# A graph network and an expert layer on one core: the last node tile's high and low parts joined into one matmul, preparation moved from VectorE to ScalarE, waits moved, branches reordered

## The diff under test

- The last source tile has 53 nodes, so its high part now sits in partitions 0 to 63 and its low part in 64 to 127 (the "twin"). The state's last columns are written twice, the counts of that tile are copied to the upper partitions by one transfer a turn, and one matmul stands for two there.
- ScalarE copies the transposed edge tables and half of the block limits, and normalises x (scale and shift), 12 tiles before and 13 after its first weight copies. VectorE did all of that.
- The last block of each slice is now found by VectorE in the second turn of the build; TensorE's early wait for it goes.
- ScalarE waits for the stored state at slice 56 instead of before slice 0.
- TensorE's program has the usual path first and the slow one behind it.
- GpSimd waits for the output transfers once at the end instead of after each expert, and starts those semaphores earlier with another small transfer.

```diff
+X_FIRST = 12
...
+TWIN = P // 2
+TWIN_COL = (NT - 1) * P
+assert TAIL <= TWIN
...
+            for w in range(TURNS):
+                c0, c1 = w * TURN_COLS, (w + 1) * TURN_COLS
+                sp.wait_ge(sem("stage_free"), GROUP // 2 * (w + 1))
+                sp.dma_start(adj[TWIN:P, NT - 1, c0:c1], adj[0:TWIN, NT - 1, c0:c1]).then_inc(sem("adj_twin"), 16)
...
+            for j in range(TT):
+                pool.dma_start(started[j:j + 1, :], eid[0:1, 0, :]).then_inc(sem(f"y_out{j}"), 16)
...
-            for j in range(TT):
-                pool.dma_start(started[j:j + 1, :].rearrange("a p -> p a"), valid[:], allow_slow_non_contiguous=True).then_inc(sem(f"y_out{j}"), 16)
...
-                for j in range(TT):
-                    pool.wait_ge(sem(f"y_out{j}"), pool.snap(pool.snap(done) * 16 + 16))
-                    pool.tensor_tensor(tock[:, e * TT + j:e * TT + j + 1], valid[:], valid[:], ALU.mult).then_inc(sem("expert_sent"), 1)
-            pool.wait_ge(sem("expert_sent"), NX * TT)
+            for j in range(TT):
+                pool.wait_ge(sem(f"y_out{j}"), pool.snap(pool.snap(done) * 16 + 16))
+                pool.tensor_tensor(tock[:, j:j + 1], valid[:], valid[:], ALU.mult).then_inc(sem("expert_sent"), 1)
+            pool.wait_ge(sem("expert_sent"), TT)
...
-            dve.wait_ge(sem("keys_t"), 1)
-
-            for i, table in ((0, key_t), (1, row_t)):
-                for h in range(2):
-                    last = v.tensor_copy(table[:, h * 2 * P:(h + 1) * 2 * P], bank[2 * i + h][:].rearrange("p (c two) -> p c two", two=2)[:, :, 0])
-            last.then_inc(sem("edge_table"), 1)
             dve.wait_ge(sem("lims_b"), 1)
-            for m in range(2):
-                for h in range(2):
-                    n = min(4, CG - 4 * h) * P
-                    last = v.tensor_copy(lim_b[:, m, h * 512:h * 512 + n], bank[4 + 2 * m + h][:, 0:n])
+            for h in range(2):
+                n = min(4, CG - 4 * h) * P
+                last = v.tensor_copy(lim_b[:, 0, h * 512:h * 512 + n], bank[4 + h][:, 0:n])
             link(last)
...
-                link(v.tensor_scalar(mask[:, 0:NB], lim_b[:, 0, 0:NB], small[:, 0:1], None, ALU.is_le))
-                link(v.scalar_tensor_tensor(mask[:, 0:NB], lim_b[:, 1, 0:NB], small[:, 1:2], mask[:, 0:NB], ALU.is_ge, ALU.mult))
-
-                link(v.scalar_tensor_tensor(e_f[2][:].rearrange("p g e -> p (g e)")[:, 0:NB], block_id[:, 0:NB], float(-NB), mask[:, 0:NB], ALU.add, ALU.mult))
+                link(v.tensor_scalar(mask[t][:, 0:NB], lim_b[:, 0, 0:NB], small[:, 0:1], None, ALU.is_le))
+                if t == 0:
+                    dve.wait_ge(sem("lim_high"), 1)
+                link(v.scalar_tensor_tensor(mask[t][:, 0:NB], lim_b[:, 1, 0:NB], small[:, 1:2], mask[t][:, 0:NB], ALU.is_ge, ALU.mult))
+
+                link(v.scalar_tensor_tensor(e_f[2][:].rearrange("p g e -> p (g e)")[:, 0:NB], block_id[:, 0:NB], float(-NB), mask[t][:, 0:NB], ALU.add, ALU.mult))
                 link(v.tensor_reduce(small[:, 2:3], e_f[2][:].rearrange("p g e -> p (g e)")[:, 0:NB], AX.X, ALU.min))
-                link(v.scalar_tensor_tensor(e_f[2][:].rearrange("p g e -> p (g e)")[:, 0:NB], block_id[:, 0:NB], 1.0, mask[:, 0:NB], ALU.add, ALU.mult))
-                link(v.tensor_reduce(bnd[:, t, 1:2], e_f[2][:].rearrange("p g e -> p (g e)")[:, 0:NB], AX.X, ALU.max))
                 link(v.tensor_scalar(bnd[:, t, 0:1], small[:, 2:3], float(NB), None, ALU.add))
-
-            link(v.tensor_copy(bound[:], bnd[:]))
-            link(v.tensor_scalar(bound[:, :, 1], bound[:, :, 1], 1, None, ALU.add))
-            v.tensor_scalar(bound[:], bound[:], 1, None, ALU.arith_shift_right).then_inc(sem("bound_col"), 1)
-
-            for t in range(SL_T):
-                link(v.scalar_tensor_tensor(more[:, t:t + 1], bnd[:, t, 1:2], float(-2 * SLOTS), bnd[:, t, 0:1], ALU.add, ALU.subtract))
...
+            dve.wait_ge(sem("rstd_ready"), 1)
+            v.scalar_tensor_tensor(shift[:], mv[:, :, 0], -1.0, rstd[:], ALU.mult, ALU.mult).then_inc(sem("shift_ready"), 1)
...
-            dve.wait_ge(sem("rstd_ready"), 1)
-            for t in range(NT):
-                v.tensor_scalar(xa[:, t, :], xa[:, t, :], mv[:, t, 0:1], rstd[:, t:t + 1], ALU.subtract, ALU.mult)\
-                 .then_inc(sem("x_norm"), 1)
...
+                if u == USES - 1:
+                    twin = r_hi[TWIN:P, NT - 1, :]
+                    v.scalar_tensor_tensor(twin, bank[4 + u % 4 if first else 2 + u % 2][TWIN:P, 0:D], 0.0, twin, ALU.max, ALU.subtract)\
+                     .then_inc(sem(again + "relu_lo"), 1)
+                    return
...
-                v.tensor_tensor(x_lo[:, :, c0:c0 + n], x_new[:, :, 0:n], x_hi[:, :, c0:c0 + n], ALU.subtract)\
-                 .then_inc(sem(again + "state_lo"), 1)
+                ins = v.tensor_tensor(x_lo[:, :, c0:c0 + n], x_new[:, :, 0:n], x_hi[:, :, c0:c0 + n], ALU.subtract)
+                if w == NW - 1:
+                    m = c0 + n - TWIN_COL
+                    ins = v.tensor_tensor(x_lo[:, :, TWIN_COL + TWIN:TWIN_COL + TWIN + m], x_new[:, :, n - m:n],
+                                          x_hi[:, :, TWIN_COL + TWIN:TWIN_COL + TWIN + m], ALU.subtract)
...
+            def last_block(t):
+                link(v.scalar_tensor_tensor(mask[t][:, 0:NB], block_id[:, 0:NB], 1.0, mask[t][:, 0:NB], ALU.add, ALU.mult))
+                link(v.tensor_reduce(bnd[:, t, 1:2], mask[t][:, 0:NB], AX.X, ALU.max))
+
+            def bounds():
+                link(v.tensor_copy(bound[:], bnd[:]))
+                link(v.tensor_scalar(bound[:, :, 1], bound[:, :, 1], 1, None, ALU.add))
+                v.tensor_scalar(bound[:], bound[:], 1, None, ALU.arith_shift_right).then_inc(sem("bound_col"), 1)
+                for t in range(SL_T):
+                    link(v.scalar_tensor_tensor(more[:, t:t + 1], bnd[:, t, 1:2], float(-2 * SLOTS), bnd[:, t, 0:1], ALU.add, ALU.subtract))
...
+                if w == 0 and b in (11, 12):
+                    last_block(b - 11)
+                if w == 0 and b == 13:
+                    bounds()
...
+            act.wait_ge(sem("keys_t"), 1)
+            for i, table in ((0, key_t), (1, row_t)):
+                for h in range(2):
+                    last = a.activation(table[:, h * 2 * P:(h + 1) * 2 * P], bank[2 * i + h][:].rearrange("p (c two) -> p c two", two=2)[:, :, 0], ACT.Copy)
+            last.then_inc(sem("edge_table"), 1)
+            act.wait_ge(sem("lims_b"), 1)
+            for h in range(2):
+                n = min(4, CG - 4 * h) * P
+                last = a.activation(lim_b[:, 1, h * 512:h * 512 + n], bank[6 + h][:, 0:n], ACT.Copy)
+            last.then_inc(sem("lim_high"), 1)
+
+            def normalise(t):
+                a.activation(xa[:, t, :], xa[:, t, :], ACT.Identity, bias=shift[:, t:t + 1], scale=rstd[:, t:t + 1]).then_inc(sem("x_norm"), 1)
+
+            act.wait_ge(sem("shift_ready"), 1)
+            for t in range(X_FIRST):
+                normalise(t)
...
+            for t in range(X_FIRST, NT):
+                normalise(t)
...
-                a.activation(x_hi[:, :, c0:c0 + n], x_new[:, :, 0:n], ACT.Copy).then_inc(sem(again + "state_hi"), 1)
+                ins = a.activation(x_hi[:, :, c0:c0 + n], x_new[:, :, 0:n], ACT.Copy)
+                if w == NW - 1:
+                    m = c0 + n - TWIN_COL
+                    ins = a.activation(x_hi[:, :, TWIN_COL + TWIN:TWIN_COL + TWIN + m], x_new[:, :, n - m:n], ACT.Copy)
+                ins.then_inc(sem(again + "state_hi"), 1)
...
-            act.wait_ge(sem("x_kept"), 32)
             for g in range(NSL):
+                if g == 2 * GROUP:
+                    act.wait_ge(sem("x_kept"), 32)
...
-            pe.wait_ge(sem("bound_col"), 1)
...
                 for q in range(q0, q1):
+                    if fused and q == NT - 1:
+                        pe.wait_ge(sem("adj_twin"), 16 * (w + 1))
                     counts = [planes[:, i, q, 0:n] for i in range(2)] if exact else [adj[:, q, c0:c0 + n]]
-                    todo = [(r, c) for c in counts for r in (r_hi, r_lo)]
+                    todo = [(r, c) for c in counts for r in ((r_hi, r_lo) if q < NT - 1 else (r_hi,))]
                     for i, (r, c) in enumerate(todo):
...
             slow = read_slow_flag(pe)
-            with pe.If(slow > 0):
+            def redo_first():
...
-            with pe.If(slow > 0):
-                all_steps(True)
             with pe.If(slow < 1):
                 all_steps(False)
+            with pe.If(slow > 0):
+                redo_first()
+                all_steps(True)
 
```

More of the change, by code:

```diff
@@ L173, in gnn_ffn @@
         lim_b = eb("lim_b", [P, 2, CG * P], F32)
+        picked = eb("picked", [P, CG, NSL * SLOTS], F32)
         block_id = eb("block_id", [P, CG * P], F32)
[L175 to L178, removed]
+        mask = [eb(f"mask{t}", [P, CG * P], F32) for t in range(SL_T)]
+        edge_end = used[0]
         edge_scope.close()
```

(53 more changed lines are left out.)

## The computation

```python
x = x + gnn(layernorm(x), ...)              # x: 3125 nodes x 256
x = x + ffn(layernorm(x)[None], ...)[0]     # 8 experts, top 2, hidden 512

def gnn(node_feats, W1, b1, W2, b2, W_ih, b_ih, W_hh, b_hh, src, dst):   # 53125 edges
    for _ in range(6):
        h = maximum(node_feats @ W1.T + b1, 0.0) @ W2.T + b2
        msg = segment_sum(h[src], dst, num_segments=n_nodes)
        gx = msg @ W_ih.T + b_ih
        gh = node_feats @ W_hh.T + b_hh
        r, z = sigmoid(xr + hr), sigmoid(xz + hz)    # thirds of gx and gh
        n = tanh(xn + r * hn)
        node_feats = (1.0 - z) * n + z * node_feats
    return node_feats
```

## The kernel as it stood

| | |
|---|---|
| median of 3 runs | 2002.0 us (2000.97 to 2004.73) |
| the profiled execution's own time | 2001.93 us |
| its span in the profile | 2000.2 us |
| mean granted TensorE clock | 0.966 |
| TensorE (PE) matmul busy | 1841.4 us, 92% |
| VectorE (DVE) busy | 1103.0 us, 55% |
| ScalarE (ACT) busy | 607.9 us, 30% |
| GpSimd (POOL) busy | 335.6 us, 17% |
| busy in 25 to 50 us | PE 4.07, DVE 22.10, ACT 0.00 |
| busy in 50 to 75 us | PE 17.73, DVE 24.45, ACT 3.53 |
| busy in 250 to 500 us | PE 245.47, DVE 192.47, ACT 109.74 |
| busy in 900 to 1200 us | PE 298.40, DVE 132.78, ACT 73.64 |
| busy in 1850 to 1900 us | PE 49.90, DVE 36.82, POOL 30.93 |

### One profiled run, no edit

How to read it: one execution, slowest core, us unless ns; L and a number is a source line. 1 busy time by engine, 2 the same in 40 slices (tenths; PEclk the granted TensorE clock), 3 DMA queues, 4 the chain that set the end, 5 groups by cost and what they waited for, 6 DMA issues and landing times.

```text
span 2000.2 us, 30299 instructions
## 1 busy us (share of the span) xinstructions
PE 1841.4 (92%) x10800; PEld 1104.3 (55%) x10801; DVE 1103.0 (55%) x2616; ACT 607.9 (30%) x1248; POOL 335.6 (17%) x454
## 2 busy tenths in 40 slices
PE   2769999999899999999999999999999999829996
PEld 1535555556444575445744457444574456629996
DVE  6868888875254552444623446244552556636775
ACT  0134444443211232122421224122241112206664
POOL 1001111110355610000000000000000023234665
PEclk8779999999999999999999999999999999959998
DMA  8940000000443400000000000000000011563543
GB/s 255 336 153 1 1 1 1 1 1 1 140 136 133 132 33 2 1 0 1 1 1 1 1 1 2 1 1 1 1 1 1 11 43 54 208 243 68 92 72 54
DMA packets 73945, 109.44 MB, mean 55 GB/s; under 512 B 11775, under 2 KB 64810, under 8 KB 72517
## 3 DMA queue, kind: packets, MB, share of 16 engines
q1 hardware_dynamic: 50526, 49.36, 7.9%
q0 software_dynamic: 18368, 38.09, 7.7%
q10 hardware_dynamic: 4902, 20.01, 2.5%
HBM read 43.59 MB, written 65.05 MB: 54 GB/s over the span
## 4 chain that ended last, share of the span: by engine, by line
PE 70%; issue 14%; POOL 7%; DVE 5%; ACT 1%; DMA 1%; SPq 1%; POOLq 0%; ACTq 0%; DVEq 0%
PE bank L1552 36%; PE bank L1576 25%; PE bank L1529 4%; PE bank L1602 4%; POOL out L581 3%; POOL slot_in L558 2%; POOL tick L580 1%; DMA x_kept<-x_lo 1%; DVE hot_key L871 1%; ACT stage L1248 1%; DVE st L665 0%; DVE xa L720 0%; POOL rstd L550 0%; PE bank L1481 0%; PE bank L1451 0%
## 5 line engine op out<-in xcount | busy, mean ns | idle before, releaser
L1552 PE MATMUL bank<-adj,r_hi 128*128 128x512 fp8e4 (+4 forms) x2100 | 731.9, 352 | 0.0
L1552 PE MATMUL bank<-adj,r_lo 128*128 128x512 fp8e4 (+4 forms) x2100 | 731.8, 352 | 0.0
L1552 PEld LDWEIGHTS bank<-adj,r_hi 128*128 128x128 f16 x2100 | 205.6, 98 | 188.2 <-issue 1.4
L1552 PEld LDWEIGHTS bank<-adj,r_lo 128*128 128x128 f16 x2100 | 205.6, 98 | 187.0 <-issue 1.1
L772 DVE SCALAR_TENSOR_TENSOR m_lo<-bank,msg_unit,m_hi 128x512 f16<-128x512 f32 (+4 forms) x84 | 57.2, 682 | 299.5 <-ACT m_hi L1182 299.4
L1576 PE MATMUL bank<-x_hi,wht_hi 128*128 128x512 f16 (+4 forms) x504 | 177.3, 352 | 0.8 <-DVE m_lo L772 0.5
L1576 PE MATMUL bank<-m_hi,wct_lo 128*128 128x512 f16 (+4 forms) x504 | 177.3, 352 | 0.0
L1576 PE MATMUL bank<-m_hi,wct_hi 128*128 128x512 f16 (+4 forms) x504 | 177.3, 352 | 0.0
L1576 PE MATMUL bank<-m_lo,wct_hi 128*128 128x512 f16 (+4 forms) x504 | 177.3, 352 | 0.0
L1576 PE MATMUL bank<-x_lo,wht_hi 128*128 128x512 f16 (+4 forms) x504 | 177.3, 352 | 0.0
L1576 PE MATMUL bank<-x_hi,wht_lo 128*128 128x512 f16 (+4 forms) x504 | 177.3, 352 | 0.0
(11 more groups left out here) (292 smaller groups left out, 2906.3 us busy)
## 6 DMA issues: line engine op xcount, KB each, us to landing
slot_in<-fill_rows SPq DMA_DIRECT2D x2, 13520.0 KB, 68.7
ffn_scratch<-pair POOLq DMA_DIRECT2D x32, 512.0 KB, 3.2
ffn_w<-ffn_scratch ACTq DMA_DIRECT2D x8, 2048.0 KB, 15.6
x_rows<-in_L_ffn_W POOLq DMA_DIRECT2D x32, 256.0 KB, 4.0
slot_x<-slot_in SPq DMA_DIRECT2D x30, 260.0 KB, 3.2
xa<-in_x SPq DMA_DIRECT2D x1, 3072.0 KB
x<-in_x ACTq DMA_DIRECT2D x1, 3072.0 KB
out<-x SPq DMA_DIRECT2D x4, 512.0 KB
```

The costliest lines, as they stand in the source:

```text
L1552: last = mm(bank[f][:, 0:n], r[:, q, f * P:(f + 1) * P], c, start=q == 0 and i == 0, stop=q == NT - 1 and i == len(todo) - 1)
```

## Expected

VectorE's small operations were taken to bound the kernel up to the first slice, TensorE from the build on. Terms 9 + 16.8 + 15.8 + 1 - 4 = 38.6 us gave 1963 us, between 1950 and 1976.

## Timing with the edit

The kernel now needs 1.8% less time.

The changed kernel takes 1966.5 us (median of four runs, 1964.6 to 1967.8) against 2002.3 us before: a ratio of 0.9819, 95% interval 0.9802 to 0.9836, or 35.8 us faster. The profiled execution spans 1964.5 us against 2000.2.

The account below looks back on a forecast made before the run.

Parts of the forecast that it names:

- preparation, to the start of the first slice's sums: Before the first slice: over 12 us leave VectorE, but ScalarE must do the 25 tiles itself, so 9 us gained.
- wait for the stored state, to the first eviction: Before the build: moving ScalarE's wait to slice 56 removes 16.8 us, since the transfer then has two turns to finish.
- joined last tile, build and steps: Message matmuls: one of 50 goes in each of 14 groups a step, 2.6 us a step, 15.8 over six.
- order of TensorE's branches: Branch costs part of 6.11 us of issue; far jump now behind the last step on the tail's path: 1 us gained.
- second turn of the build and step ends: Last blocks on VectorE, first twin transfer behind the bounds in SyncE's queue, two more step-end operations: 4 us lost together.
- expert stage: Expert waits: TensorE is full there, 49.9 of 50 us busy, so nothing gained.

## Review

### Why the prediction was right

The change made the kernel 35.8 us faster, 2002.3 to 1966.5, where 39 were forecast. Two parts made it. ScalarE no longer waits for the stored state before the first eviction: with that wait put back alone the kernel took 1985.7 us, 19.2 more (21 more when each is set against the kernel before as timed beside it). And the last tile's two matmuls are one: with that done alone in the kernel before it took 1985.0 us, 15.3 less than the 2000.3 beside it. What is left nearly cancels. The first slice's earlier sums (2.4 us that are not already in the 19.2) and the earlier expert tiles (5.5) stand against a loss of 7.0 us in the first two turns of the build. Point by point, by the profiles:

| stretch | forecast, us | measured, us |
|---|---|---|
| preparation, to the start of the first slice's sums | -9 | -4.75 |
| wait for the stored state, to the first eviction | -16.8 | -16.7 |
| joined last tile, build and steps | -15.8 | -15.3, alone |
| order of TensorE's branches | -1 | about 0 |
| second turn of the build and step ends | +4 | +6.5 in that turn, +7.0 in the first two |
| scatters to the first expert tile | not seen | -5.5 |
| expert stage | 0 | +0.6 |

- **The stored state.** The forecast took the distance from the first slice's sums (107.5 us) to the eviction (124.28) and counted all of it. That was right: ScalarE now evicts as soon as the sums are there (from the end of the sums 16.8 us before, 0.03 now), and the build behind it has the same turns with and without the wait. What the forecast did not say is that the two gains depend on each other: with the wait put back alone the sums still start 5.6 us earlier than in the kernel before, but the first eviction comes only 2.4 earlier.
- **The joined tile.** 14 matmuls a step at 0.216 us for 512 columns, on an engine busy 298 of 300 us, made 2.6 us a step; with the joined tile alone, the second step fell by 1.7 us and the third to the last by 2.4 to 3.2. The Trainium skill, "TensorE: Matmul & The Clock Gate", section "Wait — 56ns, not 53.3ns?", gives 215.7 ns from start to start for 512 columns at the full clock; the 50 matmuls in 10.81 us before agree.
- **The preparation was mis-sized.** Forecast were 9 us, since VectorE lost 12. The first slice came 4.75 us earlier in this pair (101.6 against 106.4); in the five other profiles with the new preparation it came at 99.5 to 101.2, and in the other one with the old at 108.5, so the gain is some 5 to 9 us and about 7 on average. The chain shows what took VectorE's place, though no run takes the preparation apart. GpSimd's power for the deviations, 4.37 us, had run beside VectorE's small operations (58.1 to 62.5 us, with the normalising at 67.4) and now holds ScalarE up; and ScalarE takes 12.4 us for the 25 tiles where VectorE took 8.07.
- **The term against the change was mis-sized too.** The last blocks on VectorE, the first copy of the counts behind the bounds, and the step ends were put at 4 us together. The second turn of the build alone grew by 6.5 us (43.5 to 50.0), the first two by 7.0 (77.7 to 84.7). Both causes had been named. With the first copy issued ahead of the bounds the two turns took 81.0 us, so the copy was 3.7 of it; the other 3.3 fit VectorE's operations, for which TensorE then waited, but no run takes those out. The sum left out the clock: behind TensorE's 4.0 us stop for the copy it was granted at 0.72 over 10 us. The step ends cost nothing that a run shows.
- **The branch.** The small number was right by luck, for its reason was wrong. The forecast was that a far jump at the end would return the gain. Behind the last step nothing shows: TensorE idles 4.74 us there before and after, until VectorE's rows. Instead the 6.1 us of issue went and came back inside the second step: TensorE, early, met a bias fill that ScalarE could not do while it issued loads for 10 us, and stood 7.07 us. With the old order put back alone the kernel took 1964.8 us, 35.1 faster than the kernel before and so the same; with the loads issued from SyncE and the new order, 1956.8 us, 43.5 faster, and step two fell from 251.2 to 242.2.
- **The scatters were not seen.** The forecast took the expert waits for worthless, which the expert stage's +0.6 us bears out, but passed over the small start transfers. With these put back in their old form and place alone the kernel took 1969.8 us, 30.1 faster than the kernel before instead of 35.8, and the load of the first expert tile came 9.7 instead of 5.1 us after the last scatter.

The two large terms were right in mechanism and size. That the total came within 3.5 us as well is luck: the preparation and the second turn fell short by about 7 us, the branch by 1, and the scatters gave 5.5 that nobody had counted.

### What to carry to other kernels

A wait that stands last before a stage was worth its whole distance to the next wait here, and a row of the chain gave it; a gain ahead of such a wait is mostly lost in it until the wait goes. A gain on an engine in the middle of a stage is worth only what the next engine's program leaves, so look at what that engine does just then, its issuing of loads included. Work that is moved later takes its followers in a queue with it: a transfer that an engine will wait for should not stand in a queue behind the wait for that work. Tiny transfers put behind others in the same queue can belong to the path of whoever waits for those: here two of 0.5 KB behind the scatters cost 4.6 us.

### What the runs showed of the hardware

- Issuing six loads kept ScalarE for 10.3 us (498.8 to 509.1), 5.35 of them for one of 53 KB right behind one of 3072 KB (which of the two set that time, no run shows). Moving the issues to SyncE took 9 us from the second step. The Trainium skill, "DMA: Bandwidth & Descriptors", section "Issuing engines are not separate DMA queues", says that starting transfers from several engines saves only the time to initiate them, "usually small relative to the DMA itself"; the trace agrees that the transfers themselves gained nothing (the DMA share of the stretch is 1.02 and 0.99), but here the time to initiate was not small to the engine that waited.
- A branch over the untaken bodies stopped TensorE for 6.1, 6.4 and 6.6 us in the three kernels that were profiled with it (the kernel before, the same with the joined tile, and the changed kernel with the old order), and for nothing when the taken body came first. The Trainium skill, "Runtime: NRT & Kernel Launch", section "Instruction fetch mechanics", says that a taken branch to a place outside what was fetched ahead has to wait for a fetch; the runs agree, and the page has no figure. In the kernel before the instruction queue moved three packets, 0.05 MB, between 504 and 511.5 us, around the stop; in the changed kernel it moved none from 486 to 490, around the same place.
- Two transfers of 0.5 KB each in pieces of 4 bytes took 9.1 us to land, and SyncE saw the scatters issued just before them in the same queue 4.6 us later than without them.
